# A graph-attention kernel: transfers of 125 partitions become transfers of 128, and the attributes' load starts later

**Profiler page.** The page is one execution under the profiler, slowest core; times in us unless marked ns, Lnnn a source line. Parts: engine busy times, 40 slices in busy tenths (PEclk is TensorE's granted clock), DMA queues, the critical chain, the costliest instruction groups (busy, mean ns, idle before and its releaser), DMA issues.

```text
span 1910.7 us, 24260 instructions
## 1 busy us (share of the span) xinstructions
PE 1090.3 (57%) x6835; PEld 969.9 (51%) x6837; DVE 1207.1 (63%) x2720; ACT 538.7 (28%) x1871; POOL 971.6 (51%) x813
## 2 busy tenths in 40 slices
PE   2567654555567555566677665264555565565654
PEld 1446432334457555566676664254544465564644
DVE  4755664666437444555666555166767777888988
ACT  1342332332001101111111111032445445555555
POOL 4388888888888888200000000665555554554552
PEclk9999999999999777777888777688888877778787
DMA  5799999997665555433333333566778777877773
GB/s 141 190 256 294 267 278 270 273 279 238 215 199 164 190 184 189 165 145 144 147 147 147 145 145 101 164 179 185 210 211 230 217 217 230 227 220 216 230 237 108
DMA packets 335799, 381.94 MB, mean 200 GB/s; under 512 B 49476, under 2 KB 262941, under 8 KB 335576
## 3 DMA queue, kind: packets, MB, share of 16 engines
q1 hardware_dynamic: 140685, 163.47, 27.5%
q10 hardware_dynamic: 148384, 144.24, 25.8%
q0 software_dynamic: 46608, 72.69, 13.8%
HBM read 257.00 MB, written 122.88 MB: 199 GB/s over the span
## 4 chain that ended last, share of the span: by engine, by line
DMA 55%; PE 15%; DVE 12%; issue 7%; ACT 5%; SPq 3%; ACTq 2%; POOL 1%; DVEq 0%; POOLq 0%
DMA areaB<-xs_rows 24%; DMA out_dram<-areaB 20%; DMA areaA<-local_rows 8%; PE ps L679 5%; PE ps L740 4%; PE ps L804 3%; ACT areaB L930 3%; DVE areaB L1190 2%; PE ps L580 2%; DVE areaA L1168 1%; DVE areaB L1378 1%; ACTq L894 1%; ACT areaB L829 1%; DVE areaB L1352 1%; DMA type_rows<-type_b 1%
## 5 line engine op out<-in xcount | busy, mean ns | idle before, releaser
L509 POOL DMA_INDIRECT areaB<-in_x_dram,src_idx x400 | 537.0, 1343 | 123.3 <-issue 121.2
L804 PE MATMUL ps<-areaC,areaA 128*128 x2368 | 381.4, 329 | 290.2 <-ACT ps L810 178.4
L804 PEld LDWEIGHTS ps<-areaC,areaA 128*128 128x128 f32 x2368 | 353.7, 237 | 317.9 <-issue 317.7
L569 POOL TENSOR_TENSOR areaA<-areaD,wS 128x1024 f32<-128x1024 fp8e4 x148 | 281.1, 1900 | 310.3 <-PE ps L804 306.2
L1269 DVE SCALAR_TENSOR_TENSOR areaB<-codeb,ps 128x375 f32<-128x375 bf16 (+1 forms) x402 | 194.1, 539 | 249.6 <-PE ps L580 247.1
L740 PE MATMUL ps<-WV,areaB 128*125 128x129 f32 x2400 | 339.8, 303 | 9.8 <-DVE areaB L1269 9.2
L740 PEld LDWEIGHTS ps<-WV,areaB 128*125 128x125 f32 x2400 | 329.5, 218 | 11.5 <-DVE areaB L1269 10.3
L679 PE MATMUL ps<-T,areaA 128*125 x1181 | 179.7, 261 | 189.0 <-DVE areaA L1168 130.5
L679 PEld LDWEIGHTS ps<-T,areaA 128*125 128x125 bf16 x1181 | 174.4, 180 | 207.4 <-issue 204.4
L509 POOL DMA_INDIRECT areaA<-w_rows,b_idx x10 | 9.5, 953 | 421.5 <-DMA w_rows<-areaD 418.8
L930 ACT ACTIVATE areaB<-areaB,nbias,rstd 128x128 f32<-128x128 f32 x490 | 202.6, 480 | 32.3 <-DVE nbias L1372 31.6
(11 more groups left out here) (209 smaller groups left out, 877.7 us busy)
## 6 DMA issues: line engine op xcount, KB each, us to landing
areaB<-in_x_dram SPq DMA_DIRECT2D x97, 512.0 KB, 6.6
out_dram<-areaB ACTq DMA_DIRECT2D x48, 1024.0 KB, 10.7
areaA<-local_rows SPq DMA_DIRECT2D x37, 1000.0 KB
areaC<-y_rows SPq DMA_DIRECT2D x50, 500.0 KB
xs_rows<-areaB POOLq DMA_DIRECT2D x66, 375.0 KB, 7.2
areaB<-xs_rows SPq DMA_DIRECT2D x66, 375.0 KB
y_rows<-areaB ACTq DMA_DIRECT2D x66, 375.0 KB
hot_rows<-areaC SPq DMA_DIRECT2D x37, 500.0 KB
```

What stands on the lines that cost most here:

```text
L509: pool.indirect_dma_start(out=into, out_offset=None, in_=table, in_offset=bass.IndirectOffsetOnAxis(ap=idx[:, j:j + 1], axis=0)).then_inc( ...
L569: pool.tensor_tensor(M[:, s % MR:s % MR + CHUNK, :], hotN[:, c % HR, at:at + CHUNK * P].rearrange("p (s n) -> p s n", n=P), wS[:, s:s + CH ...
L804: mm(ps[:, bass.ds(at[u], P)], lhsT=M[:, (s0 + u) % MR, :], rhs=y_flat[:, bass.ds(at[CHUNK + u], P)], start=False, stop=True, skip_group_c ...
```

**Old kernel.**

| what | before |
|---|---|
| time, median of 3 runs | 1918.73 us (1909.25 to 1928.6) |
| the profiled execution's own time | 1912.54 us |
| its span | 1910.7 us |
| granted TensorE clock, mean | 0.86 |
| TensorE busy / its weight loads | 1090.3 us (57%) / 969.9 us (51%) |
| VectorE busy | 1207.1 us (63%) |
| ScalarE busy | 538.7 us (28%) |
| GpSimd busy | 971.6 us (51%) |
| moved | 381.94 MB, mean 200 GB/s |
| chain that ended last, largest shares | DMA areaB<-xs_rows 24%, DMA out_dram<-areaB 20%, DMA areaA<-local_rows 8% |

**Reference program.**

```python
def gat_conv(x, edge_index, edge_attr, W, a_src, a_dst, We, a_edge, b):
    src, dst = (edge_index[0], edge_index[1])
    n = x.shape[0]
    xs = x @ W
    al_s = xs @ a_src
    al_d = xs @ a_dst
    al_e = edge_attr @ We @ a_edge
    a = al_s[src] + al_d[dst] + al_e
    a = jnp.where(a > 0, a, 0.2 * a)
    m = jax.ops.segment_max(a, dst, num_segments=n)
    e = jnp.exp(a - m[dst])
    s = jax.ops.segment_sum(e, dst, num_segments=n)
    w = e / (s[dst] + 1e-16)
    out = jax.ops.segment_sum(w[:, None] * xs[src], dst, num_segments=n)
    return out + x + b
...
ov, orr, oi = (gat_conv(h, edge_index, edge_attr, ...) for each of the three sets of weights)
out = jnp.where(is_var, ov, jnp.where(is_red, orr, oi))   # by the type of the node
h = relu(out)
...
result = layernorm(x + h)      # x: 100000 x 128, float32
```

**Change tried.** The rows, the products and the one-hots lie in HBM and in their buffers with 128 partitions instead of 125, and so do their stores and loads. The index of the gathers has three more entries a tile, which are zero. The three spare partitions of the products' buffers `yb` carry the three biases, loaded once, and go out with each store of products; before, the biases were loaded once into the buffers of the last stage. The three spare rows of `hot_rows` take the blocks' node types, which lay in a tensor of their own (`first_rows`) and had a small load beside each load of one-hots; they are written after the last one-hot. The load of the edges' attributes is issued by ScalarE after three copies instead of before them, and what uses the attributes, the tables and the walk's begin moves three turns of the node loop later.

```diff
--- before.py
+++ after.py
@@ -70,7 +70,7 @@
-    XG = 24
+    XG = 27
     walk_at = {}
@@ -86,11 +86,10 @@
     local_rows = nc.dram_tensor("local_rows", (PAD_STEPS, EP), bf16).ap()
-    first_rows = nc.dram_tensor("first_rows", (T, PAD_STEPS, P), f8).ap()
     code_rows = nc.dram_tensor("code_rows", (TILES, EP), bf16).ap()
-    xs_rows = nc.dram_tensor("xs_rows", (EP, TILES, C), fp32).ap()
-    y_rows = nc.dram_tensor("y_rows", (EP, TILES, C), fp32).ap()
-    hot_rows = nc.dram_tensor("hot_rows", (EP, RUN, P), f8).ap()
+    xs_rows = nc.dram_tensor("xs_rows", (P, TILES, C), fp32).ap()
+    y_rows = nc.dram_tensor("y_rows", (P, TILES, C), fp32).ap()
+    hot_rows = nc.dram_tensor("hot_rows", (P, PAD_STEPS, P), f8).ap()
     w_rows = nc.dram_tensor("w_rows", (TILES, EP), fp32).ap()
@@ -136,7 +135,7 @@
         dL = sb("dL", [LANES, LE], i32)
-        src_idx = sb("src_idx", [EP, TILES], i32)
+        src_idx = sb("src_idx", [P, TILES], i32)
         d4f = sb("d4f", [LANES, Q])
@@ -154,7 +153,7 @@
         type_b = sb("type_b", [TP, TL * P], bf16)
-        dlocT = sb("dlocT", [EP, PAD_STEPS])
+        dlocT = sb("dlocT", [P, PAD_STEPS])
         wS = sb("wS", [P, PAD_STEPS])
@@ -186,14 +185,14 @@
         xD = areaB[:, 0:ND * 8 * P].rearrange("p (k j c) -> p k j c", k=ND, j=8)
-        xs = areaB[0:EP, 0:XS * PAIR * C].rearrange("p (k n) -> p k n", k=XS)
+        xs = areaB[:, 0:XS * PAIR * C].rearrange("p (k n) -> p k n", k=XS)
         xm = areaB[:, 3072:3072 + 2 * T * G * EP].rearrange("p (a t n) -> p a t n", a=2, t=T)
-        yb = areaB[0:EP, 5376:5376 + YB * PAIR * C].rearrange("p (k j c) -> p k j c", k=YB, j=PAIR)
-        xg = areaB[0:EP, 8192:8192 + 4 * PAIR * C].rearrange("p (k j c) -> p k j c", k=4, j=PAIR)
+        yb = areaB[:, 5376:5376 + YB * PAIR * C].rearrange("p (k j c) -> p k j c", k=YB, j=PAIR)
+        xg = areaB[:, 8192:8192 + 4 * PAIR * C].rearrange("p (k j c) -> p k j c", k=4, j=PAIR)
         xz = areaB[:, :].rearrange("p (k j c) -> p k j c", k=XZ, j=16)
         areaC = sb("areaC", [P, 4 * YC * P + HB * 1024])
-        hotb = areaC[0:EP, 4 * YC * P:].bitcast(f8).rearrange("p (k n) -> p k n", k=HB)
+        hotb = areaC[:, 4 * YC * P:].bitcast(f8).rearrange("p (k n) -> p k n", k=HB)
         X_sum = areaC[0:EP, 0:TILES * 4]
@@ -394,7 +393,7 @@
                     sp.dma_start(local_rows.rearrange("(i p) n -> p i n", p=P), dl_b[:, :, :]).then_inc(s_localrows, 16)
-                if g == 28:
+                if g == 31:
                     sp.wait_ge(v_tab, 1)
@@ -404,11 +403,6 @@
                     loaded += 1
-                if g == 60:
-                    sp.wait_ge(v_first, T)
-                    for t in range(T):
-                        sp.dma_start(first_rows[t].rearrange("(i p) n -> p i n", p=P), first_s[t])\
-                            .then_inc(s_firstrows, 16)
@@ -434,6 +428,11 @@
+            for t in range(T):
+                sp.dma_start(yb[EP + t:EP + t + 1, :, :, :].rearrange("a k j c -> a (k j) c"),
+                             convs[t][5].rearrange("(a r c) -> a r c", a=1, r=1).to_broadcast([1, YB * PAIR, C]))\
+                    .then_inc(s_bias, 16)
             for c in range(XS):
@@ -442,10 +441,6 @@
                          lane_cols(7)[:, 0:LE // 2].bitcast(bf16)).then_inc(s_coderows, 16)
-            for t in range(T):
-                sp.dma_start(ysb[EP + t:EP + t + 1, :, :, :].rearrange("a k j c -> a (k j) c"),
-                             convs[t][5].rearrange("(a r c) -> a r c", a=1, r=1).to_broadcast([1, 4 * YC, C]))\
-                    .then_inc(s_bias, 16)
             for c in range(PAIRS):
@@ -454,6 +449,11 @@
+            sp.wait_ge(v_first, T)
+            for k in range(HB):
+                sp.wait_ge(s_hot[k], 16 * ((X_CHUNKS - k + HB - 1) // HB))
+            for t in range(T):
+                sp.dma_start(hot_rows[EP + t].rearrange("(i p) n -> p i n", p=P), first_s[t]).then_inc(s_firstrows, 16)
             sp.dma_start(tabN, tabs[SB:KINDS * SB, :].rearrange("(a k i) s -> a k (i s)", a=1, k=4)).then_inc(s_tabn_in, 16)
@@ -462,7 +462,7 @@
                 n = min(YC, TILES - YC * j)
-                sp.dma_start(ysb[0:EP, j % 4, 0:n, :], y_rows[:, YC * j:YC * j + n, :]).then_inc(s_yl[j % 4], 16)
+                sp.dma_start(ysb[:, j % 4, 0:n, :], y_rows[:, YC * j:YC * j + n, :]).then_inc(s_yl[j % 4], 16)
@@ -483,6 +483,8 @@
             pool.memset(beside[:, :], -1).then_inc(s_pad, 1)
+            pool.memset(src_idx[:, :], 0).then_inc(s_pad, 1)
+            pool.memset(dlocT[:, :], -1.0).then_inc(s_pad, 1)
             pool.memset(ident[:, :], 0.0).then_inc(s_const, 1)
@@ -543,14 +545,10 @@
                 k = c % HR
-                pool.dma_start(hotN[0:EP, k, :], hot_rows[:, c * HC:(c + 1) * HC, :].rearrange("p s n -> p (s n)"))\
+                pool.dma_start(hotN[:, k, :], hot_rows[:, c * HC:(c + 1) * HC, :].rearrange("p s n -> p (s n)"))\
                     .then_inc(s_hotn[k], 16)
-                pool.dma_start(hotN[EP:P, k, :], first_rows[:, c * HC:(c + 1) * HC, :].rearrange("t s n -> t (s n)"))\
-                    .then_inc(s_hotn[k], 16)
             pool.wait_ge(s_firstrows, 16 * T)
-            for k in range(HB):
-                pool.wait_ge(s_hot[k], 16 * ((X_CHUNKS - k + HB - 1) // HB))
             pool.wait_ge(s_wrows, 16)
@@ -562,7 +560,7 @@
                 if i % 2 == 0:
-                    pool.wait_ge(s_hotn[c % HR], 32 * (c // HR + 1))
+                    pool.wait_ge(s_hotn[c % HR], 16 * (c // HR + 1))
                 if s >= MR:
@@ -632,7 +630,7 @@
                     pe.wait_ge(s_attr, 16)
-                    pe.wait_ge(s_pad, 3)
+                    pe.wait_ge(s_pad, 5)
                 if j < 16:
@@ -695,14 +693,14 @@
                         .then_inc(p_vsel, 1)
-                if g < 17:
-                    attr_step(g)
-                if g == 18:
+                if 3 <= g < 20:
+                    attr_step(g - 3)
+                if g == 21:
                     pe.wait_ge(v_tabF, 1)
                     transpose(bank(6)[0:KINDS * SB + 2, 0:P], tabF[:, :], P).then_inc(p_tab, 1)
-                if g in (18, 19, 20):
-                    steps_transposed(g - 18)
+                if g in (21, 22, 23):
+                    steps_transposed(g - 21)
                 if g == XG:
@@ -728,7 +726,7 @@
                     at = ((h % 2) * G + k) * C
-                    last = transpose(bank(h % 2)[:, k * EP:(k + 1) * EP], xs[:, c % XS, at:at + C], EP)
+                    last = transpose(bank(h % 2)[:, k * EP:(k + 1) * EP], xs[0:EP, c % XS, at:at + C], EP)
                 last.then_inc(p_xT, 1)
@@ -782,7 +780,6 @@
             pe.wait_ge(s_tabn_in, 16)
-            pe.wait_ge(s_bias, 16 * T)
             y_flat = ysb[:, :, :, :].rearrange("p k j c -> p (k j c)")
@@ -814,7 +811,6 @@
                     act.dma_start(col[:, t:t + 1], a.rearrange("(c a) -> c a", a=1)).then_inc(s_par, 16)
-            act.dma_start(attr[:, 0:LE * ED], edge_attr.rearrange("(p j) d -> p (j d)", j=LE)).then_inc(s_attr, 16)
@@ -823,28 +819,31 @@
+            act.dma_start(attr[:, 0:LE * ED], edge_attr.rearrange("(p j) d -> p (j d)", j=LE)).then_inc(s_attr, 16)
             for g in range(NODE8):
                 last.then_inc(a_red, 1)
-                if g < 16:
-                    j = g
+                if 3 <= g < 19:
+                    j = g - 3
                     act.wait_ge(p_attrT, j + 1)
                     copy(attrT[:, j % 2, :], bank(4 + j % 2)[:, 0:4 * LANES]).then_inc(a_attrT, 1)
-                if g in (5, 9, 13, 17):
-                    k = (g - 5) // 4
+                if g in (8, 12, 16, 20):
+                    k = (g - 8) // 4
                     act.wait_ge(p_attr, 4 * (k + 1))
                         .then_inc(a_attr, 1)
-                if g in (19, 20, 21):
-                    k = g - 19
+                if g in (22, 23, 24):
+                    k = g - 22
                     act.wait_ge(p_dl, k + 1)
+                    act.wait_ge(s_pad, 4)
                     n = 512 if k < 2 else 256
-                    copy(dlocT[:, 512 * k:512 * k + n], bank(4 + k % 2)[0:EP, 0:n]).then_inc(a_dl, 1)
+                    copy(dlocT[0:EP, 512 * k:512 * k + n], bank(4 + k % 2)[0:EP, 0:n]).then_inc(a_dl, 1)
                 if g == 50:
@@ -865,6 +864,7 @@
+            act.wait_ge(s_bias, 16 * T)
             act.wait_ge(s_coderows, 16)
@@ -875,7 +875,7 @@
                 copy(als[:, h * G:h * G + n], got[:, :, C])
-                copy(yb[:, c % YB, (h % 2) * G:(h % 2) * G + n, :], got[:, :, 0:C]).then_inc(a_y, 1)
+                copy(yb[0:EP, c % YB, (h % 2) * G:(h % 2) * G + n, :], got[:, :, 0:C]).then_inc(a_y, 1)
                 if h % 2 == 1 or h == GROUPS - 1:
@@ -1004,7 +1004,8 @@
             dve.wait_ge(p_src, 1)
-            move(src_idx[:, :].rearrange("p (l q) -> p q l", q=Q),
+            dve.wait_ge(s_pad, 3)
+            move(src_idx[0:EP, :].rearrange("p (l q) -> p q l", q=Q),
```

(6 more changed lines are left out.)

**Forecast.** It took TensorE and VectorE to bound the products' stage (5.0 us a pair) and VectorE the last stage (10.5 us a group) once transfers spread evenly: 1919 - 205 - 55 - 5 = about 1655 us, range 1580 to 1770.

**Effect.** Change in run time: -17.8%.

| what | before | after |
|---|---|---|
| time, median | 1913.99 us (1908.83 to 1928.6, 4 runs) | 1575.05 us (1570.54 to 1580.19, 4 runs) |
| ratio of after to before | | 0.822, 95% interval 0.8161 to 0.8279 |
| span of the profiled execution | 1910.7 us | 1577.0 us |
| first product on TensorE | 593.6 us | 559.4 us |
| last product | 1172.7 us | 895.6 us |

The kernel after takes 17.8% less time. The four marks cut the 333.7 us that the span lost into four parts: 34.2 us before the first product, 242.9 us in the products' stage (579.1 to 336.2 us), 2.4 us between it and the last stage (55.1 to 52.7 us), and 54.2 us from the first sum to the end (682.9 to 628.7 us).

The account below looks back on a forecast made before the run.

Parts of the forecast that it names:

- the main cause: Products' stage: transfers of 125 partitions saturate a few DMA engines, 128 spreads evenly; 8.6 to 5.5 us a pair, about 205 us less.
- The restart of TensorE: Products' stage: after each wait of about 5 us for a load, TensorE's first 18 matmuls take 4.08 us instead of 2.16.
- The time of a pair after: Products' stage: TensorE and VectorE bound a pair of groups at 5.0 us; 5.5 us taken for 67 pairs.
- contention with the gathers: Products' stage until 800 us: some contention from the gathers, for which 5.5 us a pair was taken instead of 5.0.
- The first stage: The later attributes' load and one transfer fewer per one-hot chunk: about 5 us less.
- The last stage: 49 groups of 16 blocks: evenly spread loads of products and one-hots, 13.0 to 11.8 us each, some 55 us less.
- the floor that was named for it: Last stage: VectorE's work, 0.81 x 13.0 = 10.5 us a group, is the least a group can take.
- Extra clears, biases and type rows: Added work of the change: under 5 us.

**Why the prediction named the main cause and was too small in its sum.**

The prediction named the main cause and came out 80 us too high: 1655 us, range 1580 to 1770, for a kernel that takes 1575.05 us, just under the range. Two terms of its sum were too small: what a pair of groups gains in the products' stage, and what the first stage gains.

**The main cause, right.** The prediction read from the trace that the DMA engines were only 0.38 busy while TensorE waited for them, and took it that transfers of 125 partitions (5 x 25) don't spread over the 16 engines, so that a few carry everything and are saturated, and that 128 spreads evenly. This is the measured cause, and the few are five. In the changed kernel, the rows' load, the products' store and the one-hots' store of the products' stage, put back to 125 partitions, took it from 1575.05 to 1835.27 us and that stage from 336.2 to 563.3 us; at 126 partitions it took 1576.44 us and the stage 336.0 us. What counts is how the number of partitions divides: 126 is 14 x 9, 125 is 5 x 25. Counted in the traces, the packets under way at once were exactly five in about 65% of the time at 125 partitions and fewer in less than 0.1 of 200 us, before the change as with the three transfers put back; the commonest number was 14 at 126 partitions and 16 at 128. The bytes fit: a pair of groups moved 375 + 375 + 250 KB at 125 partitions, a fifth on each of five, and 187.5 KB of codes, a sixteenth on each, 212 KB in 8.6 us. The Trainium skill, "DMA: Bandwidth & Descriptors", section "Why a DMA increments its semaphore by 16 and not by 1", has the rule: the number of engines is the largest one up to 16 that divides the size of the slowest dimension on both sides. By that rule 125 gives 5, 126 gives 14 and 128 gives 16, and the three kernels agree.

**The restart of TensorE, right.** The prediction said that each wait also cost a slow restart (4.08 us for 18 matmuls instead of 2.16). In the kernel after TensorE's products wait once in this stage, for 3.9 us, and the granted clock is 1.00 from 560 to 800 us, where it was 0.80 from 900 to 1100 us before. The Trainium skill, "TensorE: Matmul & The Clock Gate", part 1, describes the slow clock as the state without activity, 1.2 GHz, released to 2.4 GHz by sustained matmuls; in this stage the trace agrees. In another it doesn't: with the one-hots' stores alone at 125, one execution had the slow clock from 200 to 500 us with TensorE busy 172.3 of the 300 us, where the changed kernel had the fast one with 175.2 us.

**The time of a pair after, mis-sized.** The prediction found the floor, 5.0 us a pair, in the first 20 us of the stage in the kernel before, and then took 5.5 us for contention with the gathers. Measured: 336.2 / 67 = 5.02 us. There was no such wait: from 600 to 640 us, with gathers running and the DMA engines 0.96 busy, TensorE and VectorE were busy 40.00 of 40.00 us. The stage gained 242.9 us where 205 were forecast. Of these 38 us, 32 are the 0.48 us a pair; the other 6 are roundings (67 x 3.1 is 208 and not 205, and a pair took 8.64 us before, not 8.6).

**The first stage, missed.** The prediction gave about 5 us to the attributes' later load and one transfer fewer for each load of one-hots, and nothing to the changed transfers of the first stage. That stage gained 34.2 us, 29 us more than forecast. None of it is the attributes' load: alone on the kernel before it gave a ratio of 1.0015 (0.9989 to 1.0042). With the gathers and the stores of gathered rows put back to 125 the first product came 22.0 us later, and with the one-hots' stores put back 15.0 us later. That is 37.0 us together, which makes up the whole gain within the 4 us by which this stage differs between two traces of unchanged code (559.4 and 563.4 us). The sum had no term for either, though the change touches both. The gathers' part is not the main cause over again: from 200 to 500 us all the engines were busy before (a mean share of 0.96), but moved 263 GB/s in packets of 895 bytes on average, and after 288 GB/s at 0.91 in packets of 1134 bytes. The one-hots' part goes by a way that no step of the prediction has: in the walk of the first stage TensorE's sequencer loads block numbers into its registers, and a load that began 3.1 to 3.5 us after a store of one-hots of 125 partitions took 3.9 to 5.9 us, where it took 2.1 to 3.2 in the changed kernel. From 450 to 560 us these loads add up to 45.7 us with the stores at 125 and to 31.5 us in the changed kernel. Why packets of gathers of 128 are larger, and how a store hinders such a load, stays open.

**The last stage, right, with some luck in the figure.** The prediction gave 55 us to evenly spread loads of products and one-hots, which free the few engines for x and the output. Measured: 682.9 to 628.7 us, 54.2 us. With the products' loads alone put back to 125 the kernel took 1626.85 us, 52 us more, 42 of them in this stage, and the output's stores landed after 9.7 us instead of 5.8. So the products' loads are most of it. The match to 1 us is partly luck: this stage took 611.6 to 631.3 us in five traces of the same code, and 682.9 and 697.0 us in two of the code before. VectorE, the floor that was named for it, is busy 0.90 of the time there, up from 0.81.

**The rest.** Extra clears, biases and type rows were forecast under 5 us; between the last product and the first sum nothing was lost (55.1 to 52.7 us).

In sum, by the profiled executions: 38 us from the products' stage and 29 us from the first stage, together 67 of the 80 us. Of the rest 2 us lie between the stages, 5 us in the base (1918.73 us, where the runs beside the kernel after gave 1913.99) and 5 us between what the medians lost (338.9 us) and what the spans lost (333.7 us). Both missed terms erred to the same side, and the range, 75 us below the forecast, fell 5 us short.

**What to carry to other kernels.**

When an engine waits for transfers while the mean DMA share is low, work out how many of the 16 engines the shape can use, or count the packets under way in the trace: a count of partitions with no large divisor is worth padding, and 126 would have served here as well as 128. The cost of such a transfer is not its own alone: it delays whatever else needs the same few engines (the output's stores here), it can lengthen another engine's register loads, and where several such transfers crowd together it holds up the program of the engine that issues them. And when a stage's wait is taken away, use the pace that the trace shows where the wait is absent, without a margin, unless a row shows what would fill it. A row that joins several instructions (x2 and more) gives the time from the first to the last, with the waits between: look at them one by one before calling one of them slow.

**What the runs showed of the hardware that was not expected.**

A gather of 128 rows costs GpSimd less than one of 125. The shortest of the 400 gathers took 1192 ns before and 940 ns after, and 1192 ns again in the changed kernel with the gathers put back to 125; the median is the second number of three (min, median, max), first before, then after:

```profile
L509 POOL DMA_INDIRECT areaB<-in_x_dram,src_idx x400: 1192/1205/4165, 7.3 to 777.2; - x134
L509 POOL DMA_INDIRECT areaD<-dst_rows,b_idx x10: 941/946/982, 73.6 to 84.9; - x10
```

```profile
L511 POOL DMA_INDIRECT areaB<-in_x_dram,src_idx x400: 940/945/4914, 7.1 to 670.5; - x134
```

The ten gathers with 128 indices of the kernel before took 941 ns already. The last gather started at 670.5 us instead of 777.2, and the packets of GpSimd's queue fell from 46,608 to 25,040 for slightly more bytes (72.69 to 73.47 MB); with the gathers and the stores of gathered rows at 125 they are 44,240.

Another surprise is how long an issue can be held where several streams of 125 partitions crowd five engines. SyncE's issue of one load of rows took 4988 ns in the median and up to 9187 ns with 125 partitions, and 320 ns with 128 (again min, median, max; before, then after):

```profile
L434 SPq DMA_DIRECT2D areaB<-xs_rows x67: 250/4988/9187, 551.3 to 1144.3; - x67
```

```profile
L428 SPq DMA_DIRECT2D areaB<-xs_rows x67: 319/320/590, 523.6 to 874.9; - x67
```

With the one-hots' stores alone at 125 these issues took 319 ns in the median: one such stream was not enough to hold SyncE.

The third is that with the one-hots' stores at 125 partitions TensorE's loads of its registers took up to 5.9 us, where the shortest took 2.1.
